# GroupNorm and 3x3 convolution on one core: one reduction of ScalarE moved ahead of two copies

**Trace summary.** One profiled execution on the slowest core, in us unless ns is written; L12 is line 12 of the kernel. 1 busy time (PEld: TensorE's weight loads), 2 busy tenths in 40 slices (PEclk: granted clock), 3 DMA queues, 4 the chain that ended last, 5 costly groups with the idle time before them and its releaser, 6 DMA issues. The chain is left out here.

```text
span 2741.5 us, 40879 instructions
## 1 busy us (share of the span) xinstructions
PE 2679.9 (98%) x15396; PEld 1511.0 (55%) x15396; DVE 2557.5 (93%) x2607; ACT 2123.0 (77%) x1868; POOL 220.6 (8%) x266
## 2 busy tenths in 40 slices
PE   3999999999999999999999999999999999999998
PEld 2455555555555555555555555555555555555555
DVE  8999999999999999999999999999999999999997
ACT  6877787777877878787777778878778777887773
POOL 0000000000000000000000000000000000000000
PEclk7999999999999999999999999999999999999999
DMA  3665665766756757656667567566566576575653
GB/s 134 143 170 117 169 164 120 175 153 131 176 138 144 174 112 172 169 116 171 155 128 176 141 142 173 135 148 171 123 161 171 116 172 162 122 176 135 149 115 92
DMA packets 73963, 405.36 MB, mean 148 GB/s; under 512 B 8208, under 2 KB 8208, under 8 KB 40848
## 3 DMA queue, kind: packets, MB, share of 16 engines
q0 software_dynamic: 36720, 133.71, 36.6%
q1 hardware_dynamic: 37152, 270.81, 26.2%
HBM read 136.58 MB, written 134.22 MB: 99 GB/s over the span
## 5 line engine op out<-in xcount | busy, mean ns | idle before, releaser
L411 PE MATMUL prod<-v_hi,u_hi 128*128 128x504 f16 (+1 forms) x3072 | 1168.2, 380 | 27.6 <-DVE v_lo L582 24.1
L411 PE MATMUL prod<-v_lo,u_hi 128*128 128x504 f16 (+1 forms) x3072 | 1168.1, 380 | 0.0
L411 PE MATMUL prod<-v_hi,u_lo 128*128 128x504 f16 (+1 forms) x3072 | 1167.9, 380 | 0.0
L265 ACT ACTIVATE v_lo<-item 128x2048 f16<-128x2048 f32 x255 | 487.1, 1910 | 365.4 <-DVE item L557 218.3
L424 PE MATMUL prod<-v_hi,ue_hi 128*128 128x256 f16 x2048 | 559.8, 273 | 12.7 <-ACT first L288 10.2
L424 PE MATMUL prod<-v_lo,ue_hi 128*128 128x256 f16 x2048 | 559.6, 273 | 0.0
L424 PE MATMUL prod<-v_hi,ue_lo 128*128 128x256 f16 x2048 | 559.5, 273 | 0.0
L411 PEld LDWEIGHTS prod<-v_hi,u_hi 128*128 128x128 f16 x3072 | 301.0, 98 | 385.8 <-issue 25.9
L411 PEld LDWEIGHTS prod<-v_hi,u_lo 128*128 128x128 f16 x3072 | 301.1, 98 | 364.4 <-issue 2.2
L411 PEld LDWEIGHTS prod<-v_lo,u_hi 128*128 128x128 f16 x3072 | 301.1, 98 | 356.9 <-issue 1.4
L269 ACT ACTIVATE v_hi<-item 128x2048 f16<-128x2048 f32 x255 | 484.3, 1899 | 0.0
(11 more groups left out here) (101 smaller groups left out, 2323.8 us busy)
## 6 DMA issues: line engine op xcount, KB each, us to landing
xbuf<-in_x_dram SPq DMA_DIRECT2D x128, 1024.0 KB, 6.6
out_dram<-xbuf SPq DMA_DIRECT2D x128, 1024.0 KB, 4.2
v_lo<-item POOLq DMA_DIRECT2D x255, 512.0 KB, 5.9
xbuf<-in_L_conv_weight_dram SPq DMA_DIRECT2D x1, 1152.0 KB, 5.1
item<-in_L_conv_weight_dram SPq DMA_DIRECT2D x1, 1152.0 KB, 7.4
```

The lines of the kernel that those rows point to most:

```text
L265: nc.scalar.activation(v_lo[:, k, :], item[:, k % 2, :], ACT.Copy, scale=-1.0).then_inc(nhi_ready, 1)
L411: ins = nc.tensor.matmul(bank[:, :, o0:o1], w[:, 2 * k + b, col:col + P], v[:, ci, :, b, o0 + kw - 1:o1 + kw - 1], start=(n == 0), stop=(n ...
```

**Starting point.**

| what | value |
|---|---|
| time, median of 3 runs | 2742.99 us (2741.58 to 2743.15) |
| the profiled execution | 2743.33 us, its span 2741.5 us |
| mean granted TensorE clock | 0.992 of full speed |
| TensorE busy | 2679.9 us (98%) |
| VectorE busy | 2557.5 us (93%) |
| ScalarE busy | 2123.0 us (77%) |
| GpSimd busy | 220.6 us (8%) |
| DMA | 148 GB/s on average, 405.36 MB |
| one unit of TensorE, by the chain that ended last | 31.12 us on line 411 (pairs), 10.48 us on line 424 (ends) |
| load of a piece of x (1024 KB), issue to landing | 6.6 us |

**Task.**

```python
# x: (32, 256, 64, 64) float32, weight: (256, 256, 3, 3) float32
def _gn(v, G=32, eps=1e-5):
    B_, C_, H_, W_ = v.shape
    g = v.reshape(B_, G, C_ // G, H_, W_)
    m = jnp.mean(g, axis=(2, 3, 4), keepdims=True)
    s = jnp.var(g, axis=(2, 3, 4), keepdims=True)
    return ((g - m) / jnp.sqrt(s + eps)).reshape(v.shape)

x = x + _L0_conv_ref(_gn(x), L0_conv_weight)   # 3x3, padded by 1
```

**Patch.** In the units with `h == 0` (but for the last image), ScalarE's fourth `add_up` of the next image, which came after the two coarse copies of the next unit's pair A, comes before them. Nothing is added or removed.

```diff
                 copy_first(u, B, 0)
+                if h == 0 and stats:
+                    add_up(i + 1, 1 - par, 1, 1, 2 * u)
                 if ahead:
                     minus_high(u + 1, A)
                     high(u + 1, A)
-                if h == 0 and stats:
-                    add_up(i + 1, 1 - par, 1, 1, 2 * u)
                 copy_first(u, B, 1)
                 keep_inner(u, 0)
                 keep_inner(u, 1, 4 * (i + 2) if h == 0 and stats else 0)
```

**Outcome.** Run time stayed within half a per cent, down by 0.38%.

The changed kernel takes 2732.82 us (median of 6 runs, 2731.66 to 2733.59) where the kernel before takes 2743.07 us beside it (2741.58 to 2744.18): 0.9962 of its time, with a 95% interval of 0.995 to 0.9975, or 10.25 us less. The profiled execution took 2733.06 us, its span is 2731.2 us.

What follows compares the result with a forecast made beforehand. TensorE, busy for 98% of the span, was taken to bound the kernel; fourteen waits (9.1 us) and the first unit's (about 2.1 us) sum to 11.2 us, up to 14 us with the clock: 2731.5 us, range 2728 to 2737 us.

Steps and rivals of the forecast that it cites:

- first step: ScalarE before pair A's coarse copies: 4.09 us idle takes the whole moved add_up, 1.9 us plus some 0.2 us.
- the way by which the change would have lost: Units with h == 0: fourth piece's late load holds the coarse copies, 31 units at 0.3 us, about 2752 us.
- second step: TensorE's wait for the line 288 copy: matmuls start 0.76 us apart against a 0.11 us pace, a 0.65 us loss.
- forecast as 9.1 us: TensorE's waits for the line 288 copy outside the first unit: fourteen go whole, making 9.1 us.
- The step that missed: Line 288 copy ends near 1350.0 us, TensorE ready near 1351.2 us, whole wait goes; VectorE catches up every second image.
- forecast as 2.1 us and perhaps a little more: First unit's 3.83 us wait shrinks by about 2.1 us, perhaps a little more if the clock stays up.
- the first unit's lead: Rival in an experiment: later units live on the first unit's lead, under 2736 us; no chance given.
- ScalarE has too much work in each unit with four sums: Rival in an experiment: the jump is a coincidence, 14 long units stay, 2743 us; no chance given.

**Why the prediction was right, and what it left out.**

**The main cause is shown.** TensorE stood still because ScalarE copied the inner results too late: in 14 units, one behind each jump back of VectorE's two-image loop, TensorE lost 0.60 to 0.66 us waiting for the second copy of `keep_inner` (line 288), with which ScalarE takes away the results of `inner`. Moving the fourth partial sum, which takes 1.90 us from its start to that of the next copy, out of the stretch ahead of that copy cut the losses behind the first unit from 8.8 us to 1.3 us. The first unit was 2.96 us shorter, which is less sure (below). Together this is 10.3 us in the two traces (with 0.12 us lost at the start), 10.25 us by the medians. Where the sum was left in its place and merely halved, the kernel took 2733.14 us beside 2742.25 us, so it is the length of the stretch that counts.

**The prediction's first step, that the sum fits into ScalarE's idle time ahead of pair A's coarse copies, held.** The idle time was 4.09 us and is 2.19 us. The copies start no later in relation to VectorE's rows. What was mis-sized is what the stretch loses: the forecast added 0.2 us for the sum's read to 1.9 us, but the next copy starts 1.90 us behind the sum's start, and the idle time shrank by just 1.90 us. The piece of x was there in time; the way by which the change would have lost, a late load, did not come up in this unit.

**The second step, that a wait costs more than its idle figure, held.** The waits' view listed 0.49 us where the starts of the matmuls showed 0.65 us. By the matmuls' starts the 14 units lost 8.8 us, forecast as 9.1 us.

**The step that missed: the prediction had the whole wait go, and had VectorE catch up in every second image.** It does not catch up. In the unit that it worked out, the copy was to end 1.2 us before TensorE is ready; it ended 0.34 us before TensorE's next matmul. There VectorE's first operation behind the jump started 9.34 us after TensorE's pair A, where it had been 8.38 us. The lag grows through the run. It can be read from the start of `inner` on TensorE and that of VectorE's line 597 (the row differences for the next pair B), here in three units of the changed kernel that each stand directly behind a jump:

```profile
340.06 4.41 DVE L597 TENSOR_TENSOR diff<-xn 128x4096 f32<-128x4096 f32 x1
340.93 0.27 PE L424 MATMUL prod<-v_hi,ue_hi 128*128 128x256 f16 x1
...
673.27 4.42 DVE L597 TENSOR_TENSOR diff<-xn 128x4096 f32<-128x4096 f32 x1
673.72 0.27 PE L424 MATMUL prod<-v_hi,ue_hi 128*128 128x256 f16 x1
...
1505.92 0.27 PE L424 MATMUL prod<-v_hi,ue_hi 128*128 128x256 f16 x1
1506.27 4.42 DVE L597 TENSOR_TENSOR diff<-xn 128x4096 f32<-128x4096 f32 x1
```

VectorE is 0.87 us ahead, then 0.45 us, then 0.35 us behind. It loses some 0.1 us to TensorE with each turn of two images, in most of them. The first operations behind two jumps in a row start 166.49 to 166.85 us apart, where TensorE needs 166.4 us for the same two images (4 units of 41.60 us). In such a turn, from 1983.98 to 2150.50 us, VectorE is busy for 157.1 us, the jump takes 3.3 us and waits for ScalarE take 3.5 us. From 1386 us on, TensorE has to wait again; ScalarE, then TensorE:

```profile
1380.28 1.91 ACT L265 ACTIVATE v_lo<-item 128x2048 f16<-128x2048 f32 x1 [2.67 <-DVE item L557]
...
1385.60 0.69 ACT L288 ACTIVATE first<-prod,unsc 128x512 f32<-128x512 f32 x1
...
1386.06 0.27 PE L424 MATMUL prod<-v_hi,ue_lo 128*128 128x256 f16 x1
1386.35 0.28 PE L424 MATMUL prod<-v_hi,ue_hi 128*128 128x256 f16 x1
```

Eight units of the second half lose 0.09 to 0.45 us, 1.3 us in all, so the loop gave 7.5 us and not 9.1 us. They are not the units that were long before: each is the second unit behind a jump (`h == 1`), which holds no partial sum at all. There the copy is late because VectorE's rows for the next pair A come late. These steps are so short that the waits' view leaves most of them out. With six images in each turn of VectorE's loop the changed kernel had none of them and took 2730.03 us; beside it the kernel before took 2742.25 us. The new limit is thus the turn of two images on VectorE, with its jump and its waits for ScalarE in it. Only the jump's part in it was tested.

**The first unit gave 2.96 us, forecast as 2.1 us and perhaps a little more.** The step from one matmul's start to the next around the wait shrank by 1.88 us (from 4.09 to 2.21 us), which is the sum's 1.90 us and not the 2.1 us of the forecast. The rest goes with TensorE's clock. Behind the wait the matmuls' starts lay 0.21 us apart where they lie 0.11 us apart at full clock, in the kernel before from 96.66 to 102.18 us and in the changed one only from 95.55 to 98.96 us. The granted clock from 97 to 105 us was 0.67 of full speed before, a mean of the two levels of 1.2 and 2.4 GHz, and 0.88 after.

This part is less sure than the others, because it changes from one execution to the next. With the sum in its old place that step was 4.09 us in one profile and 2.83 us in another, of the kernel before with six images in VectorE's turn, and the unit took 59.01 and 56.28 us. With the sum moved in the first image the step was 2.21 us in all three profiles, and the unit took 56.05, 54.39 and 54.39 us. So the shorter step is shown, but the 2.96 us are those of one pair of profiles.

Two misses, 1.6 us too much for the loop and 0.9 us too little for the first unit, partly cancelled, and the forecast of 2731.5 us came within 1.4 us of the measured 2732.82 us. That the total came so near is in part luck.

**The rival causes.** That the gain comes from the first unit's lead was tested: with the move in image 0 alone the kernel took 2739.74 us, 2.5 us below before, and the 14 long units stayed. That ScalarE has too much work in each unit with four sums was tested too: the kernel before with six images in VectorE's turn had 4 long units and took 2735.26 us. The 14 long units thus took both, a fourth sum in ScalarE's stretch and a jump of VectorE's loop just before it. With the sum moved none of these 14 was long, and with fewer jumps only the 4 behind a jump were.

**What stays open.** In the kernel before, VectorE's first operation behind a jump always started 8.33 to 8.38 us after TensorE's pair A, whether VectorE had finished 4.29 or 4.73 us after it, so its idle time was 3.6 to 4.1 us. In the changed kernel VectorE arrives later, and its idle time is 3.3 us nearly every time. In each of these idle times a packet of the instruction queue starts, 1.9 to 2.0 us ahead of VectorE's first operation in both kernels, so the packet is late together with the operation. What holds them back is not known.

**What to carry to other kernels.**

When the bounding engine loses a fraction of a microsecond in some units only, list the units' lengths and ask what the long ones share: here it was another engine's loop turn, which made the work that the wait named come too late. The engine named in the wait can be relieved by moving work into idle time that ends on something else, but the gain stops where the next engine's period begins, so compare that period (jump included) with the bounding engine's over a whole turn, and follow the distance between them over many turns. A lag that grows by 0.1 us a turn shows in no total of waits until it has used up the slack.

**What the runs showed of the hardware that was not expected.**

- A jump back of VectorE's loop costs 3.3 to 4.1 us, which the profile calls "issue". VectorE in the changed kernel:

```profile
1313.53 0.69 DVE L663 TENSOR_TENSOR xbuf<-xbuf,extra 128x512 f32<-128x512 f32 x1
1317.55 1.26 DVE L611 SCALAR_TENSOR_TENSOR diff<-diff 128x1056 f32<-128x1056 f32 x1 [3.33 <-issue]
```

  A packet of the instruction queue moves at that time, at each of the 14 jumps: in the kernel before, the view of the DMA queues for 1321 to 1322 us, inside the idle time from 1319.36 to 1323.23 us, has one (packets, MB, share; the view does not say for which engine).

```profile
q14 instruction: 1, 0.01, 1.9%
```

  Over the whole run this queue moved 80 packets in the kernel before; with VectorE's loop of six images, and 4 jumps instead of 14, it moved 51 (packets, MB, share of 16 engines):

```profile
q14 instruction: 51, 0.42, 0.0%
```

  The Trainium skill, in Runtime: NRT & Kernel Launch, Instruction fetch mechanics, says that a taken branch to code outside what is loaded forces a DMA fetch of the target before execution can go on. The packets and the idle time agree with it. ScalarE, which also loops over two images, showed no such idle time at its turns (none of 0.15 us or more under "issue" behind 150 us), and why it does not is not shown. With VectorE alone changed, 4 jumps instead of 14 made the kernel before faster by 7.0 us.

- The first unit's length changes between executions of the same instructions (in kernels that differ only in VectorE's later loop): 59.01 and 56.28 us with the sum in its old place, 56.05 and 54.39 us with it moved. TensorE's stretches at half pace ahead of 130 us held 48 matmuls in the kernel before and 24 in the changed one with six images in VectorE's turn. The same wait of 2.21 us from start to start was followed by half pace in the changed kernel (clock 0.95 of full speed from 95 to 130 us) and by full pace in that one (1.00). The kernel before spread over 3.2 us in its runs (2740.63 to 2743.82 us); how much of this is the start was not measured.
